# Biases added by VectorE in an expert mixture, the branch sum shared with GpSimd, eight weight buffers, and fillers in three routing fronts

### What does this kernel compute?

```python
# feed-forward 1 (H = 256)
h = jax.nn.silu(x_sorted @ w1[e]) * (x_sorted @ w3[e]);  y = h @ w2[e]
# feed-forward 2 (D_FF = 512)
h = jnp.einsum('td,edf->etf', tokens, W1) + b1[:, None, :]
even = (jnp.arange(E) % 2 == 0)[:, None, None]
a = jnp.where(even, jax.nn.gelu(h, approximate=False), jax.nn.silu(h))
y = jnp.einsum('etf,efd->etd', a, W2) + b2[:, None, :]
out = jnp.einsum('te,etd->td', comb, y)
```

### What was edited?

In the second mixture a tile's weight row grows from 512 to 644 columns: 512 of weights, 4 of up bias and 128 of down bias. The two bias matmuls and the splitting on GpSimd are gone. ScalarE halves the 4 bias columns; VectorE forms h/2 with its bias in SBUF from PSUM, forms the second branch from it, and adds the down bias as it takes the output from PSUM. The sum of the two branches is made for 384 of 512 columns by GpSimd and for 128 by VectorE. The down product runs one step later (4 instead of 3). In both mixtures there are eight weight buffers instead of four, up results have two banks instead of three and output banks are three instead of two, and VectorE takes an output one step earlier in the first. In the three fronts TensorE multiplies ones, 512 columns of bfloat16, three times after each of the first three groups and once after each of the other five.

```diff
                         pe.wait_ge(normed, n * TILES + t + 1)
                         tr = pe.transpose(pT[n % 2][:, t * T:(t + 1) * T], xn[:, n % BUFS, t, :], g.ident[:, :])
                     tr.then_inc(turned, 1)
+                    keep_busy(pe, g, idle, 3 if n < 3 else 1)
                 if n >= 1:
...
-class BiasSplit:
...
-    def run(self, pool, g, mix):
-        whole, mark = mix.b_parts[0], mix.b_parts[1]
-        ch = Chain(pool, self.split)
-        source = whole
-        for level, rest in zip(self.level, self.rest):
-            ch.link(pool.tensor_scalar(level[:, :], source, 1.0, None, ALU.mult))
-            ch.link(pool.tensor_tensor(rest[:, :], source, level[:, :], ALU.subtract))
-            source = rest[:, :]
-        ch.mark(pool.tensor_scalar(whole, whole, mark[:, 0:1], None, ALU.mult))
-        for i, rest in enumerate(self.rest):
-            ch.mark(pool.tensor_scalar(rest[:, :], rest[:, :], mark[:, i + 1:i + 2], None, ALU.mult))
-        pool.wait_ge(self.split, ch.n - 1)
-        ch.link(pool.tensor_tensor(whole, whole, self.rest[0][:, :], ALU.add))
-        ch.mark(pool.tensor_tensor(g.bias_parts[:, :], whole, self.rest[1][:, :], ALU.add))
-        ch.mark(pool.tensor_scalar(g.bias_ones[:, :], mark[:, 3:], 1.0, None, ALU.mult))
...
         @block.gpsimd
         def _(pool):
             for i in range(PACK):
                 pool.memset(place[:, i:i + 1], float(E ** i)).then_inc(weighed, 1)
-            if bias:
-                pool.wait_ge(g.weights_in[bias.load], 16 * len(g.loads[bias.load]))
-                split.run(pool, g, bias)
...
-            ch.link(dve.tensor_scalar(parity[:, 1, :], expert_i[:, :], 0.5, None, ALU.mult))
-            ch.mark(dve.tensor_scalar(parity[:, 0, :], parity[:, 1, :], -2.0, 1.0, ALU.mult, ALU.add))
+            ch.mark(dve.tensor_scalar(parity[:, 1, :], expert_i[:, :], 1.0, None, ALU.mult))
+            ch.mark(dve.tensor_scalar(parity[:, 0, :], expert_i[:, :], -2.0, 2.0, ALU.mult, ALU.add))
...
     N, FH = USED_TILES, mix.hidden
     HC, UC = FH // P, 512 // P
     gelu = mix.kind == "logits_first"
-    AHEAD, DEEP, OUTS, KEPT = 8, 3, 4, 4
-    UP, DOWN = 1, 3
+    AHEAD, DEEP, OUTS, KEPT = 8, 3, 4, 8
+    UP, DOWN = 1, 4 if gelu else 3
+    WIDE = 512 + HC + D if gelu else 512
+    B_UP, B_DOWN = slice(512, 512 + HC), slice(512 + HC, WIDE)
+    SHARE = 3 * FH // 4
     with ExitStack() as ctx:
         m = Memory(nc, ctx, mix.name + "e")
         xg, xT = m.sb("xg", [P, AHEAD, D]), m.sb("xT", [P, 2, P])
         first, hT = m.sb("first", [P, DEEP, FH]), m.sb("hT", [P, DEEP, FH])
-        y, w_up = m.sb("y", [P, OUTS, D]), m.sb("w_up", [P, KEPT, 512])
-        pX, pY = ([m.ps(f"{k}{i}") for i in range(2)] for k in ("pX", "pY"))
-        pU = [m.ps(f"pU{i}") for i in range(DEEP)]
+        y, w_up = m.sb("y", [P, OUTS, D]), m.sb("w_up", [P, KEPT, WIDE])
+        pX, pU = ([m.ps(f"{k}{i}") for i in range(2)] for k in ("pX", "pU"))
+        pY = [m.ps(f"pY{i}") for i in range(DEEP)]
         xg_in = [m.sem(f"xg_in{i}") for i in range(AHEAD)]
         w_in = [m.sem(f"w_in{i}") for i in range(KEPT)]
         y_out = [m.sem(f"y_out{i}") for i in range(OUTS)]
-        turned, x_copied, upped, acted, risen, gated, downed, y_made = (m.sem(k) for k in (
-            "turned", "x_copied", "upped", "acted", "risen", "gated", "downed", "y_made"))
+        turned, x_copied, upped, halved, biased, acted, risen, shared, gated, downed, y_made = (m.sem(k) for k in (
+            "turned", "x_copied", "upped", "halved", "biased", "acted", "risen", "shared", "gated", "downed", "y_made"))
         if gelu:
-            tanh_h = m.sb("tanh_h", [P, DEEP, FH])
+            hid, second, rise = (m.sb(k, [P, DEEP, FH]) for k in ("hid", "second", "rise"))
+        w_free, u_free = (y_made, biased) if gelu else (upped, gated)
         block = ctx.enter_context(nc.Block())
 
         @block.gpsimd
         def _(pool):
-            for n in range(N):
+            def gather(n):
                 if n >= AHEAD:
                     pool.wait_ge(turned, n - AHEAD + 1)
                 pool.indirect_dma_start(xg[:, n % AHEAD, :], None, rows,
                                         bass.IndirectOffsetOnAxis(ap=index[:, n:n + 1], axis=0)
                                         ).then_inc(xg_in[n % AHEAD], 16)
 
+            if not gelu:
+                for n in range(N):
+                    gather(n)
+                return
+            for n in range(AHEAD):
+                gather(n)
+            for n in range(N):
+                pool.wait_ge(risen, n + 1)
+                if n >= DEEP:
+                    pool.wait_ge(downed, n - DEEP + 1)
+                pool.tensor_tensor(hT[:, n % DEEP, 0:SHARE], first[:, n % DEEP, 0:SHARE],
+                                   rise[:, n % DEEP, 0:SHARE], ALU.add).then_inc(shared, 1)
+                if n + AHEAD < N:
+                    gather(n + AHEAD)
+
         @block.sync
         def _(sp):
             experts = Experts(sp, packed)
@@ -2182,20 +2170,21 @@
             def weights(n):
                 e = experts.of(n)
                 if n >= KEPT:
-                    sp.wait_ge(upped, n - KEPT + 1)
-                sp.dma_start(w_up[:, n % KEPT, :], mix.w_up[:, bass.ds(e * 512, 512)]).then_inc(w_in[n % KEPT], 16)
+                    sp.wait_ge(w_free, n - KEPT + 1)
+                sp.dma_start(w_up[:, n % KEPT, :], mix.w_up[:, bass.ds(e * WIDE, WIDE)]).then_inc(w_in[n % KEPT], 16)
 
             def store(n):
                 sp.wait_ge(y_made, n + 1)
                 sp.dma_start(results[n * P:(n + 1) * P, :], y[:, n % OUTS, :]).then_inc(y_out[n % OUTS], 16)
 
-            for n in range(KEPT - 1):
+            early = KEPT - DOWN - 1 if gelu else KEPT - UP
+            for n in range(early):
                 weights(n)
             for t in range(N + DOWN + 1):
-                if t + KEPT - 1 < N:
-                    weights(t + KEPT - 1)
                 if t > DOWN:
                     store(t - DOWN - 1)
+                if t + early < N:
+                    weights(t + early)
             for i in range(OUTS):
                 sp.wait_ge(y_out[i], 16 * len(range(i, N, OUTS)))
 
@@ -2211,38 +2200,34 @@
                     pe.transpose(pX[n % 2][:, 0:P], xg[:, n % AHEAD, :], g.ident[:, :]).then_inc(turned, 1)
                 n = t - UP
                 if 0 <= n < N:
-                    if gelu:
-                        e = experts.of(n)
                     pe.wait_ge(w_in[n % KEPT], n // KEPT * 16 + 16)
                     pe.wait_ge(x_copied, n + 1)
-                    if n >= DEEP:
-                        pe.wait_ge(gated, n - DEEP + 1)
-                    if gelu:
-                        pe.matmul(pU[n % DEEP][:, :], g.bias_parts[:, bass.ds(e * P, P)], g.bias_chunk, start=True,
-                                  stop=True)
+                    if n >= 2:
+                        pe.wait_ge(u_free, n - 1)
                     for c in range(UC):
-                        mm = pe.matmul(pU[n % DEEP][:, c * P:(c + 1) * P], w_up[:, n % KEPT, c * P:(c + 1) * P],
-                                       xT[:, n % 2, :], start=not gelu, stop=True, skip_group_check=gelu)
+                        mm = pe.matmul(pU[n % 2][:, c * P:(c + 1) * P], w_up[:, n % KEPT, c * P:(c + 1) * P],
+                                       xT[:, n % 2, :], start=True, stop=True)
                     mm.then_inc(upped, 1)
                 n = t - DOWN
                 if 0 <= n < N:
                     e = experts.of(n)
                     pe.wait_ge(gated, n + 1)
-                    if n >= 2:
-                        pe.wait_ge(y_made, n - 1)
                     if gelu:
-                        pe.matmul(pY[n % 2][:, 0:D], g.bias_row, g.bias_parts[:, bass.ds(e * D, D)], start=True,
-                                  stop=False)
+                        pe.wait_ge(shared, n + 1)
+                    if n >= DEEP:
+                        pe.wait_ge(y_made, n - DEEP + 1)
                     for c in range(HC):
-                        mm = pe.matmul(pY[n % 2][:, 0:D], hT[:, n % DEEP, c * P:(c + 1) * P],
-                                       mix.w_down[:, bass.ds(e * FH + c * D, D)], start=(c == 0 and not gelu),
-                                       stop=(c == HC - 1))
+                        mm = pe.matmul(pY[n % DEEP][:, 0:D], hT[:, n % DEEP, c * P:(c + 1) * P],
+                                       mix.w_down[:, bass.ds(e * FH + c * D, D)], start=(c == 0), stop=(c == HC - 1))
                     mm.then_inc(downed, 1)
 
         @block.scalar
         def _(act):
             for t in range(N + UP):
                 n = t
+                if n < N and gelu:
+                    act.wait_ge(w_in[n % KEPT], n // KEPT * 16 + 16)
+                    act.mul(w_up[:, n % KEPT, B_UP], w_up[:, n % KEPT, B_UP], 0.5).then_inc(halved, 1)
                 if n < N:
                     act.wait_ge(turned, n + 1)
```

(138 more changed lines are left out.)

### What does the profiler show before the change?

The page is one execution under the profiler, slowest core; times in us unless marked ns, Lnnn a source line. Parts: engine busy times, 40 slices in busy tenths (PEclk is TensorE's granted clock), DMA queues, the critical chain, the costliest instruction groups (busy, mean ns, idle before and its releaser), DMA issues. The chain is left out here.

```text
span 1656.7 us, 44366 instructions
## 1 busy us (share of the span) xinstructions
PE 1309.7 (79%) x15172; PEld 1026.7 (62%) x15172; DVE 930.6 (56%) x2887; ACT 700.9 (42%) x1976; POOL 578.6 (35%) x788
## 2 busy tenths in 40 slices
PE   4676867999982699489997399998499999863664
PEld 2554755777761599478785177776277777662342
DVE  6596993455457433347765655555455555467321
ACT  4663533555521534134452455554144444334321
POOL 0001422111106655156530433330765553000586
PEclk9998986999975699858995589999599999955798
DMA  3102100000010488311101144552111000130132
GB/s 94 24 17 87 46 1 10 10 7 6 4 40 13 123 245 233 93 41 45 42 23 51 38 134 145 145 143 78 36 28 25 23 21 10 61 119 4 29 43 34
DMA packets 106213, 98.27 MB, mean 59 GB/s; under 512 B 35726, under 2 KB 81614, under 8 KB 105292
## 3 DMA queue, kind: packets, MB, share of 16 engines
q1 hardware_dynamic: 91788, 74.21, 15.4%
q0 software_dynamic: 14272, 22.04, 6.6%
HBM read 75.01 MB, written 19.92 MB: 57 GB/s over the span
## 5 line engine op out<-in xcount | busy, mean ns | idle before, releaser
L962 DVE TENSOR_REDUCE a_nmax<-a_pS 128x8 f32<-128x616 f32 x128 | 102.2, 798 | 129.5 <-PE a_pS L806 122.9
L929 ACT ACTIVATE a_exT<-a_pST 77x2048 f32<-77x2048 f32 x64 | 119.9, 1873 | 60.8 <-PE a_pST L835 60.8
L983 DVE RECIPROCAL a_over<-a_pO 128x128 f32<-128x128 f32 x64 | 61.3, 958 | 97.1 <-PE a_pO L849 39.0
L830 PE MATMUL a_pST<-a_qT,a_kS 32*77 32x128 f32 x2048 | 109.1, 281 | 0.0
L791 POOL TENSOR_TENSOR a_kS<-a_kT,a_quad 128x308 f32<-128x308 f32 x64 | 44.8, 700 | 180.4 <-ACT a_xT L915 167.9
L2174 POOL DMA_INDIRECT m2e_xg<-rows,m_index x71 | 67.1, 945 | 115.1 <-PE m2e_pX L2211 109.3
L806 PE MATMUL a_pS<-a_kS,a_qT 32*128 32x308 f32 x512 | 100.4, 468 | 6.3 <-POOL a_kS L791 3.7
L835 PE MATMUL a_pST<-a_nT,a_pick_s 32*77 32x128 f32 x2048 | 104.4, 273 | 0.0
L2280 DVE SCALAR_TENSOR_TENSOR m2e_tanh_h<-m2e_tanh_h,m2e_pU 128x512 f32<-128x512 f32 x71 | 48.8, 687 | 84.9 <-ACT m2e_first L2259 84.9
L2224 PE MATMUL m2e_pU<-m2e_xT,m2e_w_up 128*128 128x128 f32 x568 | 85.6, 296 | 0.0
L2257 ACT ACTIVATE m2e_tanh_h<-m2e_pU,m_parity 128x512 f32<-128x512 f32 x71 | 48.8, 687 | 83.2 <-PE m2e_pU L2224 83.2
(11 more groups left out here) (524 smaller groups left out, 3644.3 us busy)
## 6 DMA issues: line engine op xcount, KB each, us to landing
m1e_w_up<-in_up SPq DMA_DIRECT2D x71, 256.0 KB
m2e_w_up<-in_up SPq DMA_DIRECT2D x71, 256.0 KB
results<-m1e_y SPq DMA_DIRECT2D x71, 64.0 KB
results<-m2e_y SPq DMA_DIRECT2D x71, 64.0 KB
a_ctxT<-in_ctxT SPq DMA_DIRECT2D x64, 38.5 KB, 1.8
g_x<-in_x SPq DMA_DIRECT2D x2, 1024.0 KB, 6.8
g_down_swiglu<-in_down SPq DMA_DIRECT2D x2, 1024.0 KB, 7.7
g_down<-in_down SPq DMA_DIRECT2D x1, 2048.0 KB, 10.1
```

What stands on the lines that cost most here:

```text
L830: pe.matmul(pST[0:S, q, j * T:(j + 1) * T], group(kS, q)[:, d.v, j, :], group(qT, q)[:, d.v, :], start=True, stop=False)
L929: act.activation(exT[:, d.two, :].rearrange("s (q x) -> s q x", q=G), pST[0:S, :, :], ACT.Exp, scale=float(W) ** -0.5).then_inc(exped, 1)
L962: return dve.tensor_reduce(to, pS[:, :, 0:J * S].rearrange("p q (j s) -> p q j s", s=S), AX.X, ALU.max, negate=True).then_inc(maxed, 1)
L983: dve.reciprocal(over[:, :], pO[:, TOTAL]).then_inc(divided, 1)
```

### What were the times without the change?

| what | value |
|---|---|
| median time, all runs | 1650.9 us (1649.86, 1650.9, 1653.83) |
| profiled execution | 1658.52 us, span 1656.7 us, mean granted TensorE clock 0.854 |
| three fronts | about 18, 19 and 20 us, TensorE busy 17.4, 18.0 and 18.6, granted clock 0.58, 0.50, 0.50 |
| first mixture, routing and index | 502 to 555 us |
| first mixture, experts | 555 to 686 us: TensorE busy 118.1, VectorE 44.3, ScalarE 47.1, GpSimd 67.3, granted clock 0.95; VectorE, ScalarE and TensorE end waits for weights of 9.5 us |
| second mixture, routing and index | 901 to 948 us |
| second mixture, experts | 948 to 1153 us: TensorE busy 201.6, VectorE 116.4, ScalarE 109.4, GpSimd 62.4, granted clock 0.97 |
| one tile of its middle, start to start | 2.76 us (1051.18 to 1053.94 us, weight loads of two transposes) |
| two tiles of the first mixture, start to start | 1.45 us (620.30 to 621.75) and 1.77 us (621.75 to 623.52) |
| VectorE comparison of 128x256 f32 in the second routing (line 1621) | 424 ns |
| one gather on GpSimd | 0.94 us |
| GpSimd product of 128x1024 f32 (line 655) | 2.03 us |

### What was predicted before the run?

TensorE was taken to set the pace of the second mixture's experts, busy 201.6 of 205 us. Savings of 25 + 10 + 8 + 2 = 45 us gave a forecast of 1606 us, range 1578 to 1628.

### What happened to the run time?

New time over old: 0.9599, so faster.

The changed kernel took 1586.61 us (median of 4 runs, 1574.37 to 1593.77) against 1651.32 us before (median of 4, 1649.86 to 1653.83): the ratio is 0.9599, 95% interval 0.953 to 0.9668, so it is faster by 64.7 us between medians. The profiled execution took 1574.37 us.

The account below looks back on a forecast made before the run.

Parts of the forecast that it names:

- Second experts: Second mixture's experts: without bias matmuls a tile falls from 2.76 to 2.4 us, about 25 us saved over 71 tiles.
- a guess for their disturbance: Second mixture's experts: VectorE and GpSimd disturb each other, so the tile was put at 2.4 us, above VectorE's 1.97.
- VectorE's quarter of the sum would wait for GpSimd's part: Second mixture's experts: the lift releases both parts together, so VectorE's quarter, about 0.25 us, probably waits for GpSimd.
- First routing: First mixture's routing: removing GpSimd's bias split saves 10 us, most of the 12.3 us VectorE busy-time difference between routings.
- Fronts: Three fronts: fillers cost TensorE time and return about as much if the clock rises, 2 us gained in all.
- The cost of 6 us: Each front: 14 filler matmuls at some 0.4 us cost up to 6 us of TensorE.
- First experts: First mixture's experts: eight weight buffers and a third output bank may give 8 us.
- The wait for an output bank: First mixture's experts: steps alternate between 1.45 and 1.77 us; a third output bank, with eight buffers, may give 8 us.
- The waits for weights, put at 9.5 us: First mixture's experts: the stage waits 9.5 us for weights, to be eased by eight weight buffers.

### Why the time fell within the forecast range, and which terms were wrong

The kernel went from 1651.3 to 1586.6 us. Predicted were 1606 us and a range of 1578 to 1628: 45 us were forecast to go and 64.7 went, and the shortfall lies in two terms, the fronts and the first mixture's experts. The main cause, 24.3 of the 67.6 us that the touched stages lost, is the removal of two bias matmuls per tile from TensorE, which set the pace of the second mixture's experts: leaving just these matmuls out of the old kernel took that stage from 209.6 to 147.3 us. The change keeps 24.3 us of the 62.3, since the work that replaces them makes VectorE and GpSimd the limit (busy 100.0 and 92.8 of 100 us in the middle of the stage). The other parts are 16.9 us from the fillers in the fronts, 15.3 us in the first mixture's experts and 11.1 us from the bias split taken off GpSimd.

- **Second experts, forecast 25 us, measured 24.3.** The tile was forecast at 2.4 us and is 2.43. That the number fits so well is partly luck: the forecast added up 1.97 us of VectorE operations and 1.70 of GpSimd's gather and addition, and put the tile above both by a guess for their disturbance. Measured, GpSimd's two take 2.25 us (1.24 and 1.01, where 0.94 and 0.76 were counted). The step behind it was half right: GpSimd and VectorE do hold each other up, but it was said that VectorE's quarter of the sum would wait for GpSimd's part. It does not, at 0.275 us. VectorE's next lift waits, the operation that forms the second branch of the activation from two operands in SBUF. One tile of VectorE and GpSimd in the changed kernel, in order of time (start, us):

```profile
1010.36 1.24 POOL L2147 DMA_INDIRECT m2e_xg<-rows,m_index  x1 [0.16 <-issue]
...
1011.62 1.01 POOL L2161 TENSOR_TENSOR m2e_hT<-m2e_first,m2e_rise 128x384 f32<-128x384 f32 x1
...
1011.68 1.51 DVE L2268 SCALAR_TENSOR_TENSOR m2e_rise<-m2e_second,m_parity,m2e_hid 128x512 f32<-128x512 f32 x1
...
1012.80 1.24 POOL L2147 DMA_INDIRECT m2e_xg<-rows,m_index  x1 [0.16 <-issue]
...
1013.12 0.28 DVE L2288 TENSOR_TENSOR m2e_y<-m2e_pY,m2e_w_up 128x128 f32<-128x128 f32 x1
...
1013.32 0.28 DVE L2276 TENSOR_TENSOR m2e_hT<-m2e_first,m2e_rise 128x128 f32<-128x128 f32 x1
...
1013.52 0.68 DVE L2259 SCALAR_TENSOR_TENSOR m2e_hid<-m2e_pU,m2e_w_up 128x512 f32<-128x512 f32 x1
...
1014.05 1.00 POOL L2161 TENSOR_TENSOR m2e_hT<-m2e_first,m2e_rise 128x384 f32<-128x384 f32 x1
...
1014.12 1.50 DVE L2268 SCALAR_TENSOR_TENSOR m2e_rise<-m2e_second,m_parity,m2e_hid 128x512 f32<-128x512 f32 x1
```

GpSimd's gather ends at 1011.60 and its addition starts at 1011.62, the lift of the next tile 0.06 us later; GpSimd ends at 1012.63, and the lift, 0.74 us when alone, at 1013.19. Addition, gather and two short gaps make the 2.43 us, and VectorE is locked in the same step. The Trainium skill, page "SBUF — State Buffer", section "Who interferes with whom", says that a VectorE instruction with two SBUF inputs contends with a GpSimd instruction that reads SBUF, and that one with at most one SBUF input, outside its 2-port modes, does not. The trace agrees on the first: the lift, with two, goes from 0.740 to 1.502 us. On the second, the bias addition, with one input in PSUM, stays at 0.677 us (0.681 without sharing), but GpSimd's addition lies beside only about its last 0.15 us. With GpSimd's bias split put back beside the first routing, a TENSOR_REDUCE with one input kept its 0.42 us in the midst of a GpSimd subtraction, but a TENSOR_SCALAR of 128x9 with one input went from 0.17 to 2.05 us (whether in a 2-port mode the trace does not show), and operations with two inputs were not always held: beside a GpSimd TENSOR_SCALAR of 2.8 us they took 1.14 to 1.23 us near its start and their usual 0.42 to 0.43 us later in it. There the measurement differs from the rule, and it is what counts.

With the whole sum on VectorE the tile was 2.06 us and the stage 161.8 us, so the sharing itself lost 23.5 us. The Trainium skill's page "GPSIMD Engine Reference", section "3.1 Elementwise — side-by-side cycle accounting", gives GpSimd 1.96 times VectorE's time for an f32 addition of 2048 elements. Here it is 1.01 us for 384 columns, beside the lift, against 0.679 for 512 on VectorE, which is 1.98 times a column.

- **First routing, forecast 10 us, measured 11.1.** The step was that VectorE's operations on SBUF wait there for GpSimd's bias split. With the split put back on other data the routing went from 40.2 to 50.6 us and one comparison of 128x256, with two inputs in SBUF, from 0.42 to 1.92 us.

- **Fronts, forecast 2 us, measured 16.9.** This step failed: it was said that the fillers cost up to 6 us of TensorE and give back about as much. They cost 14 matmuls, but with them the granted clock is 1.00 through the first two fronts and 0.88 in the third, where it had been 0.50 to 0.58. Four transposes take 0.63 us instead of 1.09, their router products 0.95 us for eight instead of 1.72, and the first front 14.6 us instead of 20.3. With only the fillers left out the fronts took 60.9 us in all, against 45.1, and the kernel 1601.2 us. The cost of 6 us was right for a front in which the clock stays low: there the same front took 26.6 us, against 20.8 before the change.

- **First experts, forecast 8 us, measured 15.3.** The wait for an output bank was rightly named beside the one for weights, but mis-sized: steps of 1.45 and 1.77 us became 1.45 in the whole middle of the stage. The waits for weights, put at 9.5 us, were 5.2 us of weight loads and 4.3 us of matmuls, much the same time counted twice, and the bank held the tile up besides. With four buffers, a third output bank and outputs taken one step earlier the stage took 122.8 us, with eight buffers, the old two banks and the old step 130.4, with both changes 114.8, against 130.1 before. Late weights cost more once the bank no longer holds TensorE up: with four buffers and the third bank the waits of the weight loads for them were 10.5 us, against 5.2.

- **What could not be forecast.** The attention stage between the mixtures took 182 to 201 us in eight traces in which its code is the same. The whole stage, in the kernel before and in the changed one (start:end, length, busy us (operations) of TensorE, its weight loads, VectorE, ScalarE and GpSimd, granted clock, DMA share, GB/s):

```profile
685.76:882.54 196.78, 163.09 (x1456) 138.50 (x1456) 122.50 (x487) 79.67 (x297) 94.16 (x166) 0.81 0.14 36
```

```profile
652.01:834.02 182.01, 147.15 (x1456) 124.89 (x1456) 122.05 (x488) 79.20 (x297) 94.35 (x166) 0.90 0.15 39
```

TensorE is busy 163.1 us before and 147.2 after for the same 1456 matmuls, at a mean granted clock of 0.81 and 0.90; the other engines' work is the same. The eight traces line up so: the stage is longest, 200.8 and 201.1 us, where the clock is lowest, 0.78 and 0.79, and what it lasts beyond TensorE's busy time is 33 to 35 us in each. So the spread is TensorE's, and goes with the clock. What decides the clock there was not tried. A spread of 19 us in one stage is larger than several of the effects above, and the runs of the changed kernel lie between 1574 and 1594 us.

### What carries over to other kernels?

When work leaves the engine that sets the pace, first read how long the stage is without it (147.3 us here) and then count the replacement by its waits, not only by its durations: three quarters of an addition, moved from VectorE to GpSimd to spare VectorE, cost 23.5 us over 71 tiles, because VectorE's next operation on two SBUF operands waited for it. Two limits that lie close together must be lifted together: eight weight buffers alone gave nothing, with a third output bank and outputs taken one step earlier 15 us. A few dense matmuls in a short stage are worth trying where the granted clock is low and TensorE is busy, and the clock of that stage has to be read afterwards, since the same fillers cost 5.8 us in a front where it did not rise.

### What did the runs show of the hardware that was not expected?

- A GpSimd addition of 128x384 f32 and a VectorE operation on two SBUF operands that starts 0.06 us after it hardly overlap: the second ends 0.56 us after the first, having taken 1.50 us instead of 0.74.
- GpSimd's gather takes 0.94 us in the first mixture and in the second before the change, but 1.24 us (median) with the change and 1.26 us with the whole sum on VectorE, where GpSimd does nothing else. What stretches it was not tried.
- The same front code with the same fillers ran at a granted clock of 1.00 (14.6 us), 0.88 (15.9 us) and 0.50 (26.6 us). Before the slow one TensorE had idled 5.9 us for the first normalised tile, before the one at 0.88 6.4 us, so that idle time alone doesn't tell them apart.
- One attention stage of the same 1456 matmuls kept TensorE busy for 147 to 168 us in eight traces, at a mean granted clock of 0.90 down to 0.79.
